# Attention values in two column halves, with the probabilities of two chunks added before the denominators

**Trace summary.** How to read it: one execution, slowest core, us unless ns; L and a number is a source line. 1 busy time by engine, 2 the same in 40 slices (tenths; PEclk the granted TensorE clock), 3 DMA queues, 4 the chain that set the end, 5 groups by cost and what they waited for, 6 DMA issues and landing times.

```text
span 3056.3 us, 42609 instructions; the slowest of 8 cores (3041.6 to 3056.3 us)
## 1 busy us (share of the span) xinstructions
PE 2855.5 (93%) x15194; PEld 1306.4 (43%) x15194; DVE 1348.5 (44%) x1790; ACT 906.2 (30%) x986; POOL 175.1 (6%) x332
## 2 busy tenths in 40 slices
PE   4899978876799999999999999999999999999999
PEld 2444433332244444444444444444444444444444
DVE  5433333234664433443643347333343446443374
ACT  4688867966521111111111110011111111111110
POOL 0000000000011100000000000111000000000000
PEclk9999989988899999999999999999999999999999
DMA  7111220123357435554644559655444556444574
GB/s 161 15 23 22 35 43 16 29 67 80 79 101 131 73 76 99 103 105 97 142 93 95 100 105 219 148 77 77 72 94 97 103 105 148 93 93 95 102 160 137
DMA packets 106057, 283.47 MB, mean 93 GB/s; under 512 B 29056, under 2 KB 46592, under 8 KB 86016
## 3 DMA queue, kind: packets, MB, share of 16 engines
q0 software_dynamic: 46976, 202.20, 37.4%
q1 hardware_dynamic: 58880, 78.55, 8.7%
HBM read 439.63 MB, written 34.73 MB: 155 GB/s over the span
## 4 chain that ended last, share of the span: by engine, by line
PE 81%; DMA 8%; DVE 5%; issue 3%; ACT 2%; SPq 1%; DVEq 0%; ACTq 0%; POOLq 0%
PE ps_f L1193 55%; PE ps_f L1225 14%; PE ps_f L643 4%; PE ps_f L574 4%; DMA dend<-rden 3%; DMA rb<-dend 2%; ACT pbuf L739 2%; PE ps_f L541 2%; DVE lnacc L140 1%; DMA xr<-xtm 1%; DMA raw<-w 1%; PE ps_f L484 1%; DMA mat<-bsp 1%; PE ps_f L1053 1%; PE ps_f L470 1%
## 5 line engine op out<-in xcount | busy, mean ns | idle before, releaser
L1193 PE MATMUL ps_f<-mat,wsum 128*128 128x512 bf16 x5760 | 1259.1, 380 | 9.5 <-DVE mat L1437 7.8
L1193 PEld LDWEIGHTS ps_f<-mat,wsum 128*128 128x128 bf16 x5760 | 564.1, 98 | 692.8 <-issue 16.3
L739 ACT ACTIVATE pbuf<-ps_f,cneg 128x1024 bf16<-128x1024 f32 x512 | 546.6, 1115 | 163.6 <-PE ps_f L541 149.5
L1193 PE MATMUL ps_f<-mat,raw 128*128 128x512 bf16 x2304 | 509.0, 379 | 0.0
L1225 PE MATMUL ps_f<-mat,raw 128*128 128x512 bf16 x2048 | 444.8, 380 | 3.6 <-DMA raw<-w 3.6
L574 PE MATMUL ps_f<-pbuf,v_sb 64*128 64x512 bf16 x2048 | 328.7, 387 | 40.7 <-DVE sO L878 35.1
L1193 PEld LDWEIGHTS ps_f<-mat,raw 128*128 128x128 bf16 x2304 | 225.4, 98 | 271.8
L1225 PEld LDWEIGHTS ps_f<-mat,raw 128*128 128x128 bf16 x2048 | 200.5, 98 | 247.7 <-issue 8.2
L1500 DVE TENSOR_TENSOR c2buf<-ps_f,c2buf 128x512 f32<-128x512 f32 x72 | 49.8, 691 | 509.0 <-PE ps_f L1193 509.0
L541 PE MATMUL ps_f<-q_sb,k_sb 64*128 64x512 bf16 x1024 | 209.2, 391 | 22.5 <-ACT pbuf L739 19.3
L1335 ACT ACTIVATE btile<-ps_f,sh_sb 128x512 bf16<-128x512 f32 x64 | 44.0, 687 | 600.5 <-PE ps_f L1193 600.4
(11 more groups left out here) (146 smaller groups left out, 1809.3 us busy)
## 6 DMA issues: line engine op xcount, KB each, us to landing
raw<-h POOLq DMA_DIRECT2D x128, 1024.0 KB, 11.2
raw<-w POOLq DMA_DIRECT2D x128, 256.0 KB, 3.7
raw<-w POOLq DMA_DIRECT2D x16, 1024.0 KB, 12.7
bsp<-btile SPq DMA_DIRECT2D x60, 256.0 KB, 11.9
mat<-bsp SPq DMA_DIRECT2D x8, 1920.0 KB, 12.4
xr<-xtm SPq DMA_DIRECT2D x16, 512.0 KB, 15.6
rb<-dend SPq DMA_DIRECT2D x64, 128.0 KB, 3.5
xres<-xst POOLq DMA_DIRECT2D x32, 256.0 KB, 5.4
```

Of the source, the lines that this page charges most:

```text
L739: sc.activation(pbuf[:, (it % 6) * 1024:(it % 6 + 1) * 1024], ps_f[:, (it % 2) * 1024:(it % 2 + 1) * 1024], AF.Exp, bias=cneg[:, u:u + 1]) ...
L1193: ins = t.matmul(dst, wt[:, k * 128:(k + 1) * 128], mat[:, k * 512:(k + 1) * 512], start=(start and k == 0), stop=(k == NP - 1), skip_grou ...
```

**Old kernel.**

| What | Before |
|---|---|
| measured time, median of 3 runs | 3059.18 us (3058.01 to 3059.98) |
| profiled execution: its own time | 3057.8 us |
| profiled execution: span of the slowest core | 3056.3 us |
| first and last exponential start at | 104.4 and 805.7 us |
| TensorE busy over the span | 2855.5 us (93%) |
| VectorE busy over the span | 1348.5 us (44%) |
| ScalarE busy over the span | 906.2 us (30%) |
| VectorE and ScalarE busy, 400 to 600 us | 69.64 and 167.06 us of 200 |
| TensorE busy, 400 to 600 us | 171.88 us of 200 |

**Task.**

```
q, k, v = layernorm(x) @ wq/wk/wv + bias          # per head, 2048 x 64
scores  = softmax(q @ k.T / 8)                     # 2048 x 2048 per head
att     = scores @ v                               # 2048 x 64 per head
x       = x + concat(att) @ wo.T + bo
x       = x + ffn(layernorm(x))                    # w1, w2, h1, h2, w3
```

**Modification.** V is kept without the ones, 64 columns for a head. For each chunk the two heads' values are two matmuls over all 128 rows, one into partitions 0 to 63 and the other into 64 to 127 of one PSUM bank. VectorE adds the probabilities of two successive chunks into a small buffer of two slots, and every second chunk two matmuls with 64 columns of ones take the denominators of both heads from the sums, into the two halves of a second bank. The sum is placed in VectorE's program after the eviction of side items of the same step. The division is one multiplication over 128 partitions. The six probability buffers come free by pairs.

```
-    v_sb = at("v_sb", 65536, TC * NPAIR * 192, BF16)
+    v_sb = at("v_sb", 65536, 12288 + TC * 512, BF16)
+    pfold = at("pfold", 106496, 2048, BF16)
...
         def vbase(c, j):
-            return (((j // 4) * TC + c) * 4 + j % 4) * 192
+            return (j // 4) * 12288 + c * 512 + (j % 4) * 128
...
-                        swap = (a % 2) ^ (1 if second else 0)
+                        for hh in range(2):
+                            o = vbase(c, j) + hh * 64
+                            t.matmul(
+                                pbank(4)[hh * 64:(hh + 1) * 64, :], v_sb[:, o:o + 64],
+                                pbuf[:, (a % 6) * 1024 + hh * 512:(a % 6) * 1024 + (hh + 1) * 512],
+                                start=(c == 0), stop=(c == TC - 1))
+                        if c % 2 == 0:
+                            return
+                        f = a // 2
+                        t.wait_ge(sem["fold"], f + 1)
                         ins = None
-                        for p0 in (0, 64):
-                            hh = (p0 // 64) ^ swap
-                            o = vbase(c, j) + hh * 64
+                        for hh in range(2):
+                            o = (f % 2) * 1024 + hh * 512
                             ins = t.matmul(
-                                pbank(4 + hh), v_sb[p0:p0 + 64, o:o + 128],
-                                pbuf[p0:p0 + 64, (a % 6) * 1024 + hh * 512:(a % 6) * 1024 + (hh + 1) * 512],
-                                start=(c == 0 and not second), stop=(c == TC - 1 and second))
-                        ins.then_inc(sem["att" if second else "rnd"], 1)
+                                pbank(5)[hh * 64:(hh + 1) * 64, :], ones_bf[:, 0:64], pfold[:, o:o + 512],
+                                start=(c == 1), stop=(c == TC - 1))
+                        ins.then_inc(sem["att"], 1)
...
                         elif 4 <= c <= 9:
-                            values(it - 4, True)
-                            values(it - 3, False)
+                            values(it - 3)
                         else:
-                            values(it - 3, True)
-                            values(it - 2, False)
+                            values(it - 2)
...
                         if it >= 6:
-                            sc.wait_ge(sem["att"], it - 5)
+                            sc.wait_ge(sem["att"], (it - 6) // 2 + 1)
...
+                    def fold(f):
+                        o, d = (2 * f % 6) * 1024, (f % 2) * 1024
+                        v.wait_ge(sem["exp"], 2 * f + 2)
+                        if f >= 2:
+                            v.wait_ge(sem["att"], f - 1)
+                        v.tensor_add(pfold[:, d:d + 1024], pbuf[:, o:o + 1024], pbuf[:, o + 1024:o + 2048]
+                                     ).then_inc(sem["fold"], 1)
...
-                        v.tensor_mul(q_sb[0:64, o:o + 512], sE[0:64, :], rb[0:64, :]).then_inc(sem["ml"], 1)
-                        v.tensor_mul(q_sb[64:128, o:o + 512], sO[64:128, :], rb[64:128, :]).then_inc(sem["ml"], 1)
+                        v.tensor_mul(q_sb[:, o:o + 512], sE, rb).then_inc(sem["ml"], 1)
...
                         if c == 13 and I >= 1:
                             divide(I - 1)
+                        if it % 2 == 0 and it >= 2:
+                            fold(it // 2 - 1)
```

More of the change, by code:

```diff
@@ L113, in build_nc @@
     nmr = at("nmr", 178592, 16, F32)
-    den = at("den", 178656, 8, F32)
-    rden = at("rden", 178688, 8, F32)
+    den = at("den", 178656, 16, F32)
+    rden = at("rden", 178720, 8, F32)
     raw = at("raw", 114688, 2 * 8192, BF16)
@@ L233, in vbase @@
         def vbase(c, j):
-            return (((j // 4) * TC + c) * 4 + j % 4) * 192
+            return (j // 4) * 12288 + c * 512 + (j % 4) * 128
         def v_out(c, grp):
             o = vbase(c, 4 * grp)
-            return v_sb[:, o:o + 768].rearrange("p (j t e) -> p j t e", t=3, e=64)[:, :, 0:3:2, :]
+            return v_sb[:, o:o + 512]
         def x2p(b, m):
@@ L408, in den_rows @@
                             sy.wait_ge(sem["rc"], I)
-                        sy.dma_start(den[:, 0:4], sE[64:65, :]).then_inc(sem["da"], 16)
-                        sy.dma_start(den[:, 4:8], sO[0:1, :]).then_inc(sem["da"], 16)
+                        for x in range(2):
+                            sy.dma_start(den[:, 4 * x:4 * x + 4], sO[64 * x:64 * x + 1, :]
+                                         ).then_inc(sem["da"], 16)
                     def den_rep(I):
@@ L417, in den_rep @@
                         if I >= 1:
-                            sy.wait_ge(sem["ml"], 2 * I)
+                            sy.wait_ge(sem["ml"], I)
                         sy.dma_start(rb[0:64, :], dend[2 * I:2 * I + 1].partition_broadcast(64)
@@ L546, in scores, with values @@
                         ins.then_inc(sem["scx"], 1)
-                    def values(a, second):
+                    def values(a):
                         if not 0 <= a < NS:
@@ L554, in values @@
                         j, qb = blocks[I]
[L555 to L568, removed]
@@ L569, in values @@
-                        swap = (a % 2) ^ (1 if second else 0)
+                        t.wait_ge(sem["exp"], a + 1)
+                        if a == 0:
+                            t.wait_ge(sem["rd"], 3)
+                        elif c == 0:
+                            t.wait_ge(sem["ev"], 2 * I)
+                        if I == 0:
+                            t.wait_ge(sem["vev"], c + 1)
+                        if c == 0 and j == 4:
+                            t.wait_ge(sem["pf"], pf_before[idx_of[("v", 7)] + 1])
@@ L631, in side_round @@
                                 t.wait_ge(sem["wo"], 16)
-                                t.wait_ge(sem["ml"], 2 * 24)
+                                t.wait_ge(sem["ml"], 24)
                             else:
@@ L655, in _ @@
                         if c == 2:
-                            values(it - 3, True)
+                            pass
                         elif c == 3:
@@ L664, in _ @@
                         elif 4 <= c <= 9:
-                            values(it - 4, True)
-                            values(it - 3, False)
-                        else:
-                            values(it - 3, True)
-                            values(it - 2, False)
+                            values(it - 3)
+                        else:
+                            values(it - 2)
                         for x, r in side[it]:
@@ L672, in _ @@
                         if c == 9:
[L673 to L679, removed]
+                            values(it - 2)
+                    values(NS - 2)
+                    values(NS - 1)
                 @blk.scalar
@@ L773, in _ @@
                 def _(v):
-                    vones = v_sb.rearrange("p (s t e) -> p s t e", t=3, e=64)
-                    v.memset(vones[:, 0:64, 1, :], 1.0).then_inc(sem["vone"], 1)
                     def stats(b):
@@ L808, in keep_v @@
                             v.wait_ge(sem["bv"], 16)
-                        v.tensor_add(v_out(c, 0),
-                                     pbank(6 + c % 2).rearrange("p (j t e) -> p j t e", t=2, e=64),
-                                     bvrep_sb[:, 0:512].rearrange("p (j t e) -> p j t e", t=2, e=64)
+                        v.tensor_add(v_out(c, 0), pbank(6 + c % 2), bvrep_sb[:, 0:512]
                                      ).then_inc(sem["vev"], 1)
@@ L870, in _ @@
                     first_max(2)
-                    v.memset(vones[:, 64:128, 1, :], 1.0).then_inc(sem["vone"], 1)
                     def keep_block(I):
-                        v.wait_ge(sem["att"], TC * (I + 1))
+                        v.wait_ge(sem["att"], TC // 2 * (I + 1))
                         if I >= 1:
-                            v.wait_ge(sem["ml"], 2 * I)
+                            v.wait_ge(sem["ml"], I)
                         v.tensor_copy(sE, pbank(4)).then_inc(sem["ev"], 1)
                         v.tensor_copy(sO, pbank(5)).then_inc(sem["ev"], 1)
+                    def fold(f):
[5 more added lines that the diff above has]
+                                     ).then_inc(sem["fold"], 1)
                     def recip(I):
                         v.wait_ge(sem["da"], 32 * (I + 1))
-                        v.reciprocal(rden, den).then_inc(sem["rc"], 1)
+                        v.reciprocal(rden, den[:, 0:8]).then_inc(sem["rc"], 1)
                     def divide(I):
@@ L909, in finish @@
                             for u in range(2):
[L910 to L913, removed]
+                                ins = v.tensor_add(v_out(2 * item[1] + u, 1), pbank(6 + u),
+                                                   bvrep_sb[:, 512:1024])
                             ins.then_inc(sem["pf"], 1)
@@ L970, in _ @@
                             ln_apply(v, 0, m, b, 2 * m + b, sem["xn0"])
+                    fold(NS // 2 - 1)
```

(8 more changed lines are left out.)

**Effect.** Change in run time: +5.4%.

| What | Before | After |
|---|---|---|
| measured time, median | 3059.66 us | 3229.08 us |
| ratio to before, 95% interval | 1 | 1.0545 (1.0529 to 1.0561) |
| span of the slowest core, profiled execution | 3056.3 us | 3226.9 us |
| exponentials start, first to last | 104.4 to 805.7 us | 104.5 to 977.5 us |

The kernel is slower by 5.45%, 167 us on 3059.66. The stretch of the exponentials grew from 701.3 to 873.0 us, by 171.7, so the whole loss lies in the attention.

A forecast was written before the change was run, and what follows sets the result against it. TensorE was taken to set the attention's pace in steps with side work, ScalarE elsewhere. Net +24 us from slots saved and changes of split, plus 40 us for the sums, gave 64 us slower: 3123 us, range 3065 to 3190.

The forecast's parts named there:

- the cost of the sums: Attention: VectorE's 256 sums, in order behind evictions, make TensorE wait; entered as 40 us in the total.
- the size of the waits for sums: Attention: an eviction ahead of a sum stops TensorE 1 to 1.5 us; 30 to 50 us for 29 projections, 8 output tiles.
- The saving and the changes of split: TensorE's full attention steps: 1.5 slots instead of 2 save 28 us, two split changes a step cost 52: net +24.
- The cost of a sum: VectorE in the attention: each of 256 sums takes about 0.69 us, read from squares of the same shape.
- The strongest way to the other side: Attention: changes of split cost nothing, sums are always early, the 28 us stay: 3031 us; faster had chance 0.16.

**Why the prediction was wrong.**

The direction was right and the mechanism was named, but the time (3226 us by the ratio) lies above the forecast of 3123 and its range of 3065 to 3190, because one term, the cost of the sums, was forecast at 40 us and measured at about 179.

**Main cause.** VectorE works through its program in order, and the sum of two chunks' probabilities stands in it behind evictions, row statistics and a division that waits for DMA. TensorE, also in order, needs the sum one or two steps later and stops: 187 us in 82 waits in the trace of the changed kernel. With the sums left out and all of TensorE's matmuls kept (those with ones then read the odd chunk's own probabilities) the kernel took 0.9961 of the time before (0.9904 to 1.0018) instead of 1.0545. With all the sums made but TensorE not waiting for them it took 1.0062 (1.0017 to 1.0107). So of the 179 us between the kernel without sums and the changed one, about 148 come from TensorE's early use of the sums and about 31 from making them. With only the order changed, the sum ahead of the evictions of its step, it took 1.0318 (1.0262 to 1.0374).

**The step that failed: the size of the waits for sums.** The prediction let TensorE wait 1 to 1.5 us at each of 29 projections and 8 output tiles and put this at 30 to 50 us (37 times 1 to 1.5 is 37 to 55). It put the sums' other effects at nothing. In the trace there are 82 waits, which average 2.3 us. The eight output tiles alone cost 3.6 to 6.5 us each, 47 us together: I had counted two evictions of 0.75 us in front of the sum and left out six operations of row statistics of 0.69 us each, and up to a second sum. I also left out the norms' maxima (1.22 us each), the rows of the layer norm (most of the 10 waits, 18.4 us, between 900 and 980 us), and the division. The division waits in VectorE's program for a round trip through DMA. The longest wait of all, 16.32 us, comes from there; timeline of the kernel after, from the DMA issue that sends the inverted denominators to TensorE's matmul:

```profile
463.05 0.58 SPq L423 DMA_DIRECT2D rb<-dend  x1
467.61 0.69 DVE L888 TENSOR_TENSOR q_sb<-sE,rb 128x512 bf16<-128x512 f32 x1 [16.34 <-DMA rb<-dend]
468.22 1.40 DVE L901 TENSOR_SCALAR k_sb<-ps_f,bks 128x512 bf16<-128x512 f32 x2
...
470.40 1.28 DVE L877 TENSOR_TENSOR pfold<-pbuf 128x1024 bf16<-128x1024 bf16 x2
471.23 0.64 PE L579 MATMUL ps_f<-pfold,ones_bf 128*64 128x512 bf16 x2 [16.32 <-DVE pfold L877]
```

This wait is not new, though. In the kernel before, VectorE stood 23.06 us at the same division and TensorE 15.53 us behind it, for a bank that VectorE had yet to evict:

```profile
393.39 0.68 DVE L888 TENSOR_TENSOR q_sb<-sE,rb 64x512 bf16<-64x512 f32 x1 [23.06 <-DMA rb<-dend]
...
396.49 1.46 PE L643 MATMUL ps_f<-xnh,wqk 64*128 64x512 bf16 x6 [15.53 <-DVE k_sb L902]
```

The round trip was long in a stretch where a load of 2 MB of weights was under way: the two stores of 2 KB took 15.9 us (median) to land there, against 2.9 over the whole attention. It was so before the change too (18.6 us beside the same load); that the load is the cause was not tested.

```profile
wo_sb<-wo POOLq DMA_DIRECT2D x1, 2048.0 KB, 17.4
...
dend<-rden SPq DMA_DIRECT2D x2, 2.0 KB, 15.9
```

**Not all of the waits is new time, and the clock adds to them.** TensorE's waits for VectorE rose from 100 to 201 us, by 101 and not by 187, since the waits for the block's copy and for evicted banks were absorbed. The stretch of the exponentials grew by 171.7 us on the slowest core. The prediction had nothing for the granted clock, which fell with the waits. The whole stretch before and after (busy time by engine, TensorE first; then granted clock, DMA share and GB/s):

```profile
104.40:805.70 701.30, 573.70 (x4612) 272.90 (x4610) 270.72 (x416) 547.34 (x513) 20.82 (x39) 0.93 0.19 36
104.50:977.50 873.00, 662.58 (x4102) 187.01 (x4100) 408.09 (x639) 555.28 (x513) 20.82 (x39) 0.86 0.15 29
```

The clock has two levels here, 1 and 0.50, so a mean of 0.93 is about 100 us at the lower one, and 0.86 about 240. As an estimate from these two means, that is up to 70 us of the growth: half of the 140 us more, if TensorE was busy in all of it. With the sums left out the mean is 0.93 again.

**The saving and the changes of split: the signs held.** The prediction had 28 us saved, because values and denominators need 1.5 slots a step instead of 2 (a slot is the 0.216 us of two matmuls side by side), and 52 us lost by two changes of split a step, from row halves to column halves of the array and back: net +24. Column halves overlap (0.24 to 0.25 us for a pair, 0.22 in row halves), and each change costs about 0.1 us, as read beforehand from the one such change in the trace before. With ones for every chunk, as many slots as before the change and two changes of split a step, the kernel took 1.0151 (1.0091 to 1.0210) of the time before, 46 us more, and 36 us more in the stretch of the exponentials, where 52 had been forecast. With the half slot saved and no sums it took 0.9961 (0.9904 to 1.0018), 4 us more in that stretch, so the two about cancel, where +24 had been forecast. The half slot is thus worth about 32 us there, near the 28. The changes of split cost less than forecast; in the same two runs TensorE's waits for VectorE were 62 and 73 us, against 100 before, which may be the reason, but it wasn't tested. The Trainium skill, in "TensorEngine Tiling (Array Packing)", section Key Properties, says that tiles operate independently and that changing the tiling mode drains the engine. The trace fits both, with 0.25 us for a pair in column halves and about 0.1 us for a change, but shows the price and not the drain itself.

**The cost of a sum: right.** 0.69 us was read from the squares, 0.685 measured.

**The strongest way to the other side** (no cost of the split, sums always early, 3031 us) was half seen: where no sum is waited for, the kernel took about 3048 us (3030 to 3065), so the condition that failed is "always early". The other condition did not hold either, since a change of split costs about 0.1 us, but half a slot saved made up for most of that.

**What to carry to other kernels.**

Before a result of one engine is put into another's path every step or two, list everything that can stand ahead of it in the producer's program, the waits for DMA among it, and compare the longest stretch with the slack of the consumer. Idle time of an engine that is half empty isn't available if its program waits in order; here the order alone was worth 69 us, and slack at the consumer 148 of the 167 lost. Waits that are already in the trace before have to be taken off, and what the clock does after a wait has to be added. A saving of half a slot on the array has to be set against the changes of split that it brings, which can be read from the distance of two starts.

**What the hardware showed that I had not expected.**

After a wait TensorE is slow for a while. Stretches of the kernel after, with busy time by engine (TensorE first), then granted clock, DMA share and GB/s:

```profile
746.00:750.00 4.00, 3.40 (x20) 0.99 (x18) 0.69 (x1) 3.75 (x4) 0.00 (x0) 1.00 0.11 35
750.00:753.20 3.20, 0.00 (x0) 0.02 (x1) 1.43 (x3) 1.27 (x2) 0.00 (x0) 0.96 0.14 44
753.20:756.00 2.80, 2.79 (x12) 0.67 (x12) 0.47 (x1) 1.45 (x2) 0.00 (x0) 0.50 0.00 0
```

TensorE had been idle for 3.2 us, waiting for a sum behind a division, and then worked for 2.8 us at a granted clock of 0.50, the level of 1.2 GHz. So a longer wait can cost more than its own length. The kernel before shows it as well, only less often: its mean granted clock over the attention was 0.93, and 0.86 after the change.
